# Second feed-forward in four half passes of 256 tokens, three of them inside the attention steps

### Which function is being tuned?

```python
def ffn(h, Wr, br, W1, b1, W2, b2, A1, B1, A2, B2):   # 8 experts, best 2, rank 16
    probs = softmax(h @ Wr + br)
    w, idx = top_k(probs, 2)
    combine = einsum('tk,tke->te', w, one_hot(idx, 8))
    t1 = einsum('td,erd->ter', h, A1)
    a = gelu_tanh((h @ W1 + b1)[:, None, :] + 2.0 * einsum('ter,efr->tef', t1, B1))
    ca = a * combine[:, :, None]
    t2 = einsum('tef,erf->ter', ca, A2)
    return ca.sum(1) @ W2 + combine.sum(-1, keepdims=True) * b2 + 2.0 * einsum('ter,edr->td', t2, B2)
...
x = x + mamba(layernorm(x))
x = x + ffn(layernorm(x))
x = x + attention(layernorm(x))   # scores of each row cut to its 64 largest, softmax, values, @ Wo + bo
x = x + ffn(layernorm(x))         # the pass that the change moves
```

### Which lines change?

The second feed-forward becomes runs 2 to 5 of 256 tokens each (`HALVES`): run r takes the two query tiles whose 8 groups have just ended. Its offsets o = 0 to 10 follow from step `EPILOGUE[r]` = 13, 21, 29, 37 on, so that runs 2 to 4 lie mostly among attention steps and run 5 behind them. A run has two banks, each holding two hidden tiles of 256 columns; scale and mix act on pairs of tiles. The heads are turned and projected per half; the bias `bo` is added by GpSimd ahead of time instead of by VectorE. Steps now go to 47.

```diff
+HALF = 2 * P
+HALVES = {r: ((r - 2) // 2, ((1, 2), (0, 3))[(r - 2) % 2]) for r in range(2, 6)}
...
     def hidden_bank(self, r, f):
         own = self.bank(r, "hidden")
+        if r >= BATCH:
+            return self.T.ps[:, own[f // 2 % 2], (f % 2) * HALF:(f % 2 + 1) * HALF]
         return self.T.ps[:, own[f % len(own)], :]
...
     def pe_base(self, pe, r, f):
         T, xT, n = self.T, self.xT(r), len(self.bank(r, "hidden"))
-        if f >= n:
+        if r >= BATCH:
+            if f % 2 == 0:
+                if f >= 4:
+                    pe.wait_ge(self.s_g[1], r * FT + f - 2)
+                elif f == 0:
+                    pe.wait_ge(self.s_wT, r + 1)
+                else:
+                    pe.wait_ge(self.s_x, self.tiles_until(r))
+        elif f >= n:
             pe.wait_ge(self.s_g[1], r * FT + f - n + 1)
...
+    def pool_scale_pair(self, pool, r, j):
+        if j == 0:
+            pool.wait_ge(self.s_wT, r + 1)
+        pool.wait_ge(self.s_g[1], r * FT + 2 * j + 2)
+        pair = self.act_pair(1, j)
+        pool.tensor_tensor(pair, pair, self.wT[:, 0:1, 0:HALF].to_broadcast([P, 2, HALF]), ALU.mult).then_inc(self.s_sc, 1)
...
-RUNS = [WIDE, PAIR, PAIR, WIDE]
+PART = dict(turn=(6,), logits=(6,), index=(6,), weights=(6,), hidden=(6, 7), ranks=(6, 7), down=(7,))
+RUNS = [WIDE, PAIR, PART, PART, PART, PART]
...
-STEPS = range(-1, GROUPS + LAG + 2)
+GPH = TPB * (AH // GH) // 2
+EPILOGUE = {r: (r - 1) * GPH + LAG + 1 for r in HALVES}
+LAST = 10
+STEPS = range(-1, max(EPILOGUE.values()) + LAST + 1)
+def halves(k):
+    return [(r, k - EPILOGUE[r]) for r in sorted(HALVES, reverse=True) if 0 <= k - EPILOGUE[r] <= LAST]
...
-    first[23], second[23], first[24], first[25] = (2, 0), (2, 1), (2, 2), (2, 3)
-    for n in range(FRONT, 18):
-        (first if n % 2 else second)[25 + (n - FRONT + 1) // 2] = (2, n)
-    for n in range(18, 22):
-        (first if n % 2 else second)[32 + (n - 17) // 2] = (2, n)
...
+def tensor_first(F, pe, r, o):
+    if o == 2:
+        F.pe_turn(pe, r)
+    elif o == 3:
+        F.pe_index(pe, r)
+    elif 4 <= o < 8:
+        j = o - 4
+        if j == 0:
+            F.pe_base(pe, r, 0)
+            F.pe_base(pe, r, 1)
+        F.pe_slot(pe, r, 2 * j, 0)
+        F.pe_slot(pe, r, 2 * j + 1, 0)
+        if j < 3:
+            F.pe_base(pe, r, 2 * j + 2)
+            F.pe_base(pe, r, 2 * j + 3)
+    elif o == 8:
+        F.pe_ranks(pe, r, 1, range(6))
+    elif o == 10:
+        F.pe_down(pe, r, 1)
+def tensor_second(F, pe, r, o):
+    if o == 2:
+        F.pe_logits(pe, r)
+    elif o == 3:
+        F.pe_weights(pe, r)
+    elif 4 <= o < 8:
+        F.pe_slot(pe, r, 2 * (o - 4), 1)
+        F.pe_slot(pe, r, 2 * (o - 4) + 1, 1)
+        if o == 7:
+            F.pe_ranks(pe, r, 0)
+    elif o == 8:
+        F.pe_ranks(pe, r, 1, range(6, FT))
+    elif o == 9:
+        F.pe_down(pe, r, 0)
...
+def vector_first(F, dve, r, o):
+    if o == 3:
+        F.dve_route(dve, r)
+    elif o == 9:
+        F.dve_mix_pair(dve, r, 3)
+        F.dve_ranks_second(dve, r)
+def vector_second(F, dve, r, o):
+    if o == 1:
+        F.dve_normed(dve, r)
+    elif o == 3:
+        F.dve_weights(dve, r)
+        F.dve_masked(dve, r)
+    elif o == 4:
+        F.dve_bias(dve, r)
+    elif o == 7:
+        F.dve_ranks_first(dve, r)
+    elif o == 8:
+        for j in range(3):
+            F.dve_mix_pair(dve, r, j)
+    elif o == 10:
+        F.dve_out(dve, r, 0)
+        F.dve_out(dve, r, 1)
...
-                elif k == 21:
-                    turn_heads(0)
-                elif PIECE1[k]:
-                    if PIECE1[k] == (2, 0):
-                        pe.wait_ge(s_x, 2)
+                elif PIECE1.get(k):
                     tensor_slot(F, pe, *PIECE1[k])
+                for r, o in halves(k):
+                    if o == 0:
+                        turn_heads(r)
+                    else:
+                        tensor_first(F, pe, r, o)
...
-            turn_heads(1)
-            finish(1)
-            pe.wait_ge(s_x, 2 * BATCH)
-            F.pe_turn(pe, 3)
-            F.pe_logits(pe, 3)
-            F.pe_base(pe, 3, 0)
...
```

More of the change, by code:

```diff
@@ L699, in buffers, with act_pair, tiles, tiles_until @@
         own = [self.aT[:, i * SEQ:(i + 1) * SEQ] for i in range(2 * FT)]
-        self.home = [own, own, own, own]
-    def act(self, r, s, f):
-        return self.home[r][s * FT + f]
+        self.own = own
+        T = self.T
+        pair = "p (f c) -> p f c"
+        wide = [T.wq[:, :, :].rearrange("p k e -> p (k e)"), T.xnT[:, 1, :, :].rearrange("p k e -> p (k e)")]
+        flat = [wide[j // 2][:, (j % 2) * SEQ:(j % 2 + 1) * SEQ] for j in range(4)]
+        flat += [T.wk[:, :, :].rearrange("p k e -> p (k e)"), T.wv[:, :, :].rearrange("p k e -> p (k e)"), self.wT[:, 1, :]]
+        self.pairs = [each.rearrange(pair, f=2) for each in flat] + [self.tm[:, :, HALF:SEQ]]
+    def act(self, r, s, f):
+        return self.own[s * FT + f] if r < BATCH else self.pairs[4 * s + f // 2][:, f % 2, :]
+    def act_pair(self, s, j):
+        return self.pairs[4 * s + j]
+    def tiles(self, r):
+        return TPB if r < BATCH else 2
+    def tiles_until(self, r):
+        return r * TPB if r <= BATCH else BATCH * TPB + (r - BATCH) * 2
+    def sums_until(self, r):
+        return r * FT if r <= BATCH else BATCH * FT + (r - BATCH) * FT // 2
+    def tile(self, r, t):
+        return r * TPB + t if r < BATCH else HALVES[r][0] * TPB + HALVES[r][1][t]
+    def chosen(self, r):
+        if r < BATCH:
+            return slice(r * TPB, (r + 1) * TPB)
+        lo, (one, two) = HALVES[r][0] * TPB, HALVES[r][1]
+        return slice(lo + one, lo + two + 1, two - one)
+    def cols(self, r):
+        return slice(0, SEQ if r < BATCH else HALF)
     def x_tile(self, r, t):
-        return self.T.x[:, (r % BATCH) * TPB + t, :]
+        return self.T.x[:, self.tile(r, t), :]
     def xT(self, r):
-        return self.T.xnT[:, r % BATCH, :, :]
+        return self.T.xnT[:, r, :, :] if r < BATCH else self.T.xnT[:, 0, :, (r % 2) * HALF:(r % 2 + 1) * HALF]
     def bank(self, r, name):
@@ L714, in shares @@
     def shares(self, r, name):
-        return bool(set(self.bank(r, name)) & set(self.bank(r - 1, "down")))
+        return r < BATCH and bool(set(self.bank(r, name)) & set(self.bank(r - 1, "down")))
     def pe_turn(self, pe, r):
         T = self.T
-        if r:
+        if r == 1:
             pe.wait_ge(self.s_ix, r)
@@ L722, in pe_turn, with turned @@
                 pe.wait_ge(self.s_x, r * TPB)
-        for t in range(TPB):
-            pe.wait_ge(self.s_xn, r * TPB + t + 1)
+        for t in range(self.tiles(r)):
+            pe.wait_ge(self.s_xn, self.tiles_until(r) + t + 1)
             for k in range(KD):
-                last = pe.transpose(T.ps[:, self.bank(r, "turn")[k], t * P:(t + 1) * P],
-                                    T.xn[:, (r % BATCH) * TPB + t, k * P:(k + 1) * P], T.ident[:, :])
+                last = pe.transpose(self.turned(r, k)[:, t * P:(t + 1) * P],
+                                    T.xn[:, self.tile(r, t), k * P:(k + 1) * P], T.ident[:, :])
         last.then_inc(self.s_xnTp, 1)
+    def turned(self, r, k):
+        turn = self.bank(r, "turn")
+        return self.T.ps[:, turn[k], :] if r < BATCH else self.T.ps[:, turn[0], k * HALF:(k + 1) * HALF]
     def pe_logits(self, pe, r):
@@ L734, in pe_logits @@
             pe.wait_ge(self.s_wT, r)
-        lg, t1 = self.bank(r, "logits")
-        for t in range(TPB):
+        lg = self.bank(r, "logits")[0]
+        for t in range(self.tiles(r)):
             for k in range(KD):
@@ L741, in pe_logits, with ranks_in @@
         for k in range(KD):
-            last = pe.matmul(T.ps[:, t1, :], T.w_ra[:, k, NE:NE + P], xT[:, k, :], start=(k == 0), stop=(k == KD - 1))
+            last = pe.matmul(self.ranks_in(r), T.w_ra[:, k, NE:NE + P], xT[:, k, :], start=(k == 0), stop=(k == KD - 1))
         last.then_inc(self.s_t1p, 1)
+    def ranks_in(self, r):
+        own = self.bank(r, "logits")
+        return self.T.ps[:, own[1], :] if r < BATCH else self.T.ps[:, own[0], HALF:SEQ]
     def pe_index(self, pe, r):
@@ L749, in pe_index, with spread @@
         for s in range(2):
-            for t in range(TPB):
-                last = pe.matmul(T.ps[:, self.bank(r, "index")[s], t * P:(t + 1) * P],
+            for t in range(self.tiles(r)):
+                last = pe.matmul(self.spread(r, s)[:, t * P:(t + 1) * P],
                                  self.idb[:, t, s:s + 1].to_broadcast([P, P]), T.ident_b[:, :], start=True, stop=True)
         last.then_inc(self.s_ixp, 1)
+    def spread(self, r, s):
+        own = self.bank(r, "index")
+        return self.T.ps[:, own[s], :] if r < BATCH else self.T.ps[:, own[0], s * HALF:(s + 1) * HALF]
     def pe_weights(self, pe, r):
@@ L782, in pe_slot, with down_out @@
         if s:
-            pe.wait_ge(self.s_g[0], r * FT + f + 1)
+            pe.wait_ge(self.s_g[0], self.through(r, f))
         else:
```

(116 more changed lines are left out.)

210 lines of the change are left out of this document (94 added, 116 removed).

### What does the profiler show before the change?

The page is one execution under the profiler, slowest core; times in us unless marked ns, Lnnn a source line. Parts: engine busy times, 40 slices in busy tenths (PEclk is TensorE's granted clock), DMA queues, the critical chain, the costliest instruction groups (busy, mean ns, idle before and its releaser), DMA issues.

```text
span 934.3 us, 13202 instructions
## 1 busy us (share of the span) xinstructions
PE 764.0 (82%) x3852; PEld 462.9 (50%) x3852; DVE 558.8 (60%) x1714; ACT 425.2 (46%) x1253; POOL 314.8 (34%) x902
## 2 busy tenths in 40 slices
PE   0858787749996998988289899888889899796998
PEld 0426534535473633556155575555554545574546
DVE  1555463642232228988886979898987748922203
ACT  0422142313311258656167667776587777221320
POOL 2122202331300136543243466653344555310030
PEclk9978887978997799979578865656777879786899
DMA  9000000000000000000000000000000000000000
GB/s 333 12 1 1 1 1 1 0 1 0 1 1 0 4 0 1 2 2 2 0 2 2 5 2 2 2 2 1 2 2 1 3 1 2 1 25 0 1 0 24
DMA packets 7111, 10.33 MB, mean 11 GB/s; under 512 B 1216, under 2 KB 5952, under 8 KB 7008
## 3 DMA queue, kind: packets, MB, share of 16 engines
q1 hardware_dynamic: 7008, 9.23, 2.9%
HBM read 8.13 MB, written 1.05 MB: 10 GB/s over the span
## 4 chain that ended last, share of the span: by engine, by line
PE 47%; DVE 20%; issue 5%; ACT 5%; DVEq 1%; POOL 0%; ACTq 0%; POOLq 0%
PE ps L810 6%; PE ps L777 5%; PE ps L786 5%; PE ps L795 4%; PE ps L1499 4%; DVE a_below L2066 3%; DVE a_below L2073 3%; PE ps L1519 3%; PE ps L1315 3%; PE ps L1443 3%; DVE a_m L2071 3%; ACT a_junk L1686 2%; DVE a_y L2028 2%; DVE a_mb L2121 2%; PE ps L1504 2%
## 5 line engine op out<-in xcount | busy, mean ns | idle before, releaser
L1686 ACT ACTIVATE a_junk<-a_y,a_thr 128x260 bf16<-128x260 f32 (+3 forms) x256 | 140.9, 558 | 0.2 <-issue 0.2
L1709 ACT ACTIVATE a_prT<-ps 128x256 f32<-128x256 f32 (+3 forms) x128 | 48.5, 430 | 57.3 <-PE ps L1504 57.3
L786 PE MATMUL ps<-f_tm,b1l 128*128 128x512 f32 x128 | 66.3, 628 | 1.8 <-ACT f_aT L850 1.6
L2066 DVE SCALAR_TENSOR_TENSOR a_below<-a_y,a_thr 128x260 f32<-128x260 f32 (+3 forms) x128 | 65.4, 551 | 0.8 <-DVE xn L2134 0.8
L777 PE MATMUL ps<-xnT,w 128*128 128x512 f32 x128 | 64.9, 637 | 0.0
L2073 DVE MATCH_REPLACE8 a_below<-a_m,a_below 128x260 f32<-128x260 f32 (+3 forms) x128 | 60.3, 478 | 0.0
L2028 DVE TENSOR_SCALAR_CACHE_REDUCE a_y<-ps,a_little 128x260 f32<-128x260 f32 (+3 forms) x64 | 33.1, 547 | 43.0 <-PE ps L1446 37.8
L1862 POOL TENSOR_TENSOR a_place<-a_rank,a_c 128x60 f32<-128x60 f32 x32 | 11.2, 349 | 138.0 <-ACT a_junk L1686 113.2
L2071 DVE MAX8 a_m<-a_below 128x8 f32<-128x260 f32 (+3 forms) x128 | 56.7, 483 | 0.0
L2075 DVE MAX8 a_m<-a_below 128x8 f32<-128x260 f32 (+3 forms) x128 | 56.5, 482 | 0.0
L863 POOL TENSOR_TENSOR f_aT<-f_aT,f_wT 128x512 f32<-128x512 f32 x24 | 30.0, 1268 | 63.8 <-ACT f_aT L850 63.4
(11 more groups left out here) (349 smaller groups left out, 1723.7 us busy)
## 6 DMA issues: line engine op xcount, KB each, us to landing
w2a<-in_w2a SPq DMA_DIRECT2D x1, 1536.0 KB, 13.6
w_in<-in_w_in SPq DMA_DIRECT2D x1, 1288.0 KB, 8.6
x<-in_x SPq DMA_DIRECT2D x1, 1024.0 KB, 5.4
w<-in_w SPq DMA_DIRECT2D x1, 1024.0 KB, 11.1
out<-x SPq DMA_DIRECT2D x8, 128.0 KB, 1.7
w_out<-in_w_out SPq DMA_DIRECT2D x1, 512.0 KB, 9.6
b1l<-in_b1l SPq DMA_DIRECT2D x1, 512.0 KB, 11.8
wq<-in_wq SPq DMA_DIRECT2D x1, 512.0 KB, 9.1
```

Source lines behind the costliest of these rows:

```text
L786: pe.matmul(self.hidden_bank(r, f), T.b1l[:, f * P:(f + 1) * P], self.tm[:, s, :], start=False, stop=True, skip_group_check=True).then_inc ...
L1686: act.activation(junk[:, u % 2, 0:width(g)], y[:, g % YR, u, 0:width(g)], ACT.Sign, bias=bias(u), scale=-1.0, accum_out=out[:, g % 2, u:u ...
L2066: dve.scalar_tensor_tensor(z, yu, thr2[:, q, u:u + 1], yu, ALU.is_lt, ALU.mult).then_inc(s_low, 1)
```

### How fast was the old version?

| | |
|---|---|
| time, median of 3 runs | 936.03 us (934.88 to 936.97) |
| profiled execution: time / span | 936.03 / 934.3 us |
| TensorE (PE) busy | 764.0 us, 82% |
| VectorE (DVE) busy | 558.8 us, 60% |
| ScalarE (ACT) busy | 425.2 us, 46% |
| GpSimd (POOL) busy | 314.8 us, 34% |
| mean granted TensorE clock | 0.819 |
| chain that ended last, by engine | PE 47%, DVE 20%, ACT 5%, issue 5% |

### Faster or slower?

The kernel needs nearly the same time, 0.49% less.

| | before | after |
|---|---|---|
| time, median | 936.38 us | 930.81 us (930.53 to 933.83) |
| span of the profiled execution | 934.3 us | 932.1 us |
| ratio | | 0.9951, 95% interval 0.9929 to 0.9972 |
| mean granted TensorE clock | 0.819 | 0.839 |

What follows compares the result with a forecast made beforehand. It took attention steps without feed-forward as VectorE-bound, those with it as TensorE-led. Saving 22 us behind the steps, with no change in the steps' price and 4 us of routing stalls, gave 18 us off: 918 us, range 898 to 938.

Steps and rivals of the forecast that it cites:

- The end: Behind the attention steps: the pass left alone shrinks from 84 us (512 tokens) to 62 us (256 tokens), 22 us saved.
- 11, partly hidden: Behind the steps: the third half pass still has its last ranks and downs there, 11 us, partly hidden.
- The price in the steps: Attention steps: 74 us of added TensorE work priced at 0.65 gives 48 us, as before, so no change.
- the stalls of three routing chains: Inside the attention steps: waits of the three half passes' routing chains, put at 4 us lost.
- the idea of clock to win: Attention steps without feed-forward: VectorE-bound, TensorE at granted clock 0.69, so added TensorE work was priced at only 0.65.
- The slower case: Attention steps: all TensorE-bound, 74 us paid in full, routing holds attention up 5 us a pass: 945 us; slower, chance 0.18.
- The 57 us of a full pass: TensorE's time for a 512-token feed-forward pass: 64 base and slot matmuls, ranks and four downs, about 57 us.
- 74 us over 24 steps: Attention steps: TensorE work of 2.6 half passes, spread at 3.5 us or so a step instead of 6.9 over few.
- The 18 us estimated for a step with feed-forward in it: Attention steps holding the second feed-forward's pieces, where TensorE leads: estimated 18 us a step.
- the 12.5 for a light one: Attention steps without feed-forward, bound by VectorE: estimated 12.5 us a step.

### Why was the prediction half right?

The direction was right, the size was not: 18 us were forecast, 5.6 came.

**The end, right.** The pass alone behind the steps was to shrink from 84 to 62 us. From the turning of the last heads to the end of the span it took 63.2 us, from 85.9. With the other three half passes left out it took 55.6 us, so the third one's leftovers cost 7.6 us there, where 11, partly hidden, had been allowed for.

**The price in the steps, wrong; this is the step that failed.** The prediction gave TensorE's added time a price of 0.65 a microsecond in the attention steps, because light steps had clock to win: 74 us for 48, the same 48 as the full pass before, plus 4 us for the stalls of three routing chains. Measured with the half passes left out, the bare steps take 261.9 us; the full pass, with its heads, had lengthened them by 58.6 us, the three half passes lengthen them by 77.3. That is 18.7 us more where 4 were forecast, and it is the main cause of the outcome: the end gave 22.7 us, and the steps took most of it back. Each of the first two half passes cost 27.7 us there, as dear a token as in the full pass (58.6 / 2 = 29.3), and about what half of the full pass had cost alone behind the steps (85.9 - 55.6 = 30.3).

**Where light steps were cheap, and where not.** The first half pass, followed step by step, cost 3.9 us in the three steps that only bring hidden tiles. Their 28 matmuls are, at 0.43 us each, an estimated 12 us of TensorE at full clock, so there the idea of clock to win held. The other 23.9 of its 27.7 us lie in three steps: 5.8 in the one with the projected heads and the norm, 5.0 in the one with the routing, 13.1 in the one whose end waits for the first expert ranks (with two of their eight tiles left, 1.72 us of matmuls instead of 5.32, this step became 3.6 us shorter). In one half pass these chains cost far more than the 4 us set down for all three. Part of this hangs on the clock: with the gelu replaced by an identity, which leaves out ScalarE's table loads, the step with the norm met small matmuls at the upper level (0.22 us a pair instead of 0.43) and took 5.0 us less.

**What holds the steps.** In the bare steps the chain of waits is mostly VectorE's, 162.4 of 261.8 us, with TensorE at 63.0. With the half passes in, TensorE has 187.6 of 339.2 us, VectorE 59.9, ScalarE 57.0 instead of 4.8. So the light step stopped being VectorE's. In the eight steps of the first half pass VectorE was busy 85.0 of 95.7 us before; with the half pass in them it works 91.7 us and stands still 31.7 instead of 10.7. ScalarE's busy time there rose from 67.9 to 91.4 us, 11.5 of it by table loads, eleven instead of two. With 18 us of matmuls (at full clock) left out of each of the three half passes and every wait kept, the steps became only 7.7 us shorter for some 45 us. TensorE's busy time fell by 19.6 us, from 298.78 to 279.16, as its granted clock fell from 0.78 to 0.67, a mix of the levels 1.2 and 2.4 GHz. The Trainium skill (TensorE: Matmul & The Clock Gate, Part 1) says that the chip sets this clock by how busy TensorE has been recently. The trace goes the same way when matmuls are left out, 0.78 to 0.67. TensorE still had 160.1 us of the chain, and of the 27.5 it gave up ScalarE, VectorE and "issue" took over 19.7.

**The rivals.** Table loads: replacing the gelu by an identity gave 12.5 us after the change, some 5 of it in the step with the norm, where no gelu runs, but 16 us in the kernel before, so they are a cost of both orders. The Trainium skill (ScalarE: Activation LUTs, What ACT_TABLE_LOAD costs) puts a switch to another set at about 1283 ns for the load and about 1380 ns of drain. The trace agrees on the load, 1283 ns each, but shows no such drain: the next activation starts 0.02 us behind the load, and the measurement decides. VectorE's new wait for the first ranks, 26.5 us in all: put later, 1.9 us. TensorE's order: with ranks and downs moved behind the scores the first half pass gained 5.9 us and later steps lost it, 931.97 us in the end. Six of eight rank tiles left out at that wait gave 7.2 us, the one place where a cut of TensorE's work was paid nearly in full; half the base matmuls left out, 10.3 us, gave none (935.71 us), at a lower mean clock.

**The slower case** (all 74 us of TensorE's time paid, 5 us of routing a pass) had the price in the steps nearly right, 77.3 us measured. It priced the full pass at 48 us where it cost 58.6, so its total came out too slow. By its own terms, 936 - 22 + 26 + 15, it is 955 us and not 945.

**Smaller slips.** The 57 us of a full pass count 64 base and slot instructions, which are 32 matmuls of two instructions each and not 64; the sum is right. 74 us over 24 steps are 3.1 us a step, not 3.5. The 18 us estimated for a step with feed-forward in it measured 15.4 (eight steps of the kernel before, from 623.6 to 746.5 us), and the 12.5 for a light one 12.0 (95.7 / 8).

**Open.** How the cost of a half pass divides between TensorE at its granted clock, ScalarE's and VectorE's work and the waiting for one another is not shown. The run with few matmuls kept 24.5 of the first half pass's 27.7 us, but it also kept the matmuls of slots, heads and routing, and ran at a lower clock. The step by step costs come from one profiled execution of each kernel.

### What carries over to other kernels?

When a pass is moved into the steps of a software pipeline, price it by what the pipeline pays, not by the time of the engine that the pass uses most: leave an existing pass out once and divide (here 58.6 us for a pass with some 57 us of TensorE time). Then look at which steps pay. Work that fills a slot, as the hidden tiles did, can be cheap in a light step; work that other engines wait for, as the norm, the routing and the first ranks, was not. And do the same ablation in the kernel before: it was what told a cost of the change from a cost that had always been there.

### What did the runs show of the hardware?

Leaving TensorE work out need not shorten TensorE's busy time by as much: with 213 matmul instructions gone, some 45 us at full clock, it was busy 279.16 instead of 298.78 us, and the granted clock went from 0.78 to 0.67. A slot matmul that stayed took 594 ns in the mean instead of 490. A matmul of 16 columns kept much of its time: 351 ns in the mean, where those of 256 beside it took 523, and its weight load stayed.
